# Cross-attention and ternary FFN on one core: host transposes, folded LayerNorm, exponent banks in pairs on half the array, keys placed by DMA

## What was changed

The host passes x, the context, all weights and the causal and padding masks transposed as well; the first LayerNorm becomes a centred Wq (the column mean taken off on the chip) and a factor in the projection's eviction. The exponent scores of two key heads go at once, each on 64 rows of the array, into two banks. The mask is put into a bank once; after the first head's exp, a second matmul takes the first head's scores off and adds the second head's (its stationary operand `KD` holds one head's keys negated above the other's). The keys are placed in their zeroed operand by four DMAs a batch. Weights become ternary by a rounding on GpSimd and a Sign on ScalarE. Quantised activations go through transposes as float16 codes. Every step of the schedule is dealt anew.

```diff
-            mm(dst, id_b[:, :], mask_k[:, b, :]..., start=True, stop=False)      # each of eight banks
-            mm(dst, KZ[:, bf, h, j, :], QA[:, bf, NR * h:NR * h + NR, :]..., start=False, stop=True)
+    def exp_scores(b, p):                          # p: four pairs of banks a batch
+        h = p // 2
+        if p == 0:
+            pe.wait_ge(m_land[b % 2], 16 * (b // 2 + 1))
+            pe.wait_ge(kd_ready, b + 1)
+        if 8 * b + 2 * p:
+            pe.wait_ge(exp_done, 8 * b + 2 * p)
+        if p % 2 == 0:
+            for n in range(2):
+                mm(ps_exp[:, n, :], id_b[:, :], mask_k[:, b, :]..., start=True, stop=False)
+        for n in range(2):
+            half = slice(2 * Q * n, 2 * Q * n + 2 * Q)
+            queries = QA[half, b % NBUF, NR * h:NR * h + NR, :]...
+            if p % 2 == 0:
+                mm(ps_exp[:, n, :], KZ[half, b % NBUF, h, 2 * n, :], queries, start=False, stop=True)
+            else:
+                mm(ps_exp[:, n, :], KD[half, b % NBUF, h, :], queries, start=False, stop=True, ...)
+    PAIR[t, i] = (b, p) for i, b, p in ((4, t - 1, 0), (6, t - 1, 1), (0, t - 2, 2), (2, t - 2, 3))
...
+    def turn_k(f):                                 # GpSimd; turn is -1, 1, -1, 1 by quarter of the partitions
+        g.tensor_scalar(KD[:, f % NBUF, :, :], kS[:, f % 2, :, :], turn[:, 0:1], None, ALU.mult)
...
-                for j in range(NJ):                # VectorE
-                    v.tensor_copy(KZ[rows, f % NBUF, :, j, :], bank[rows, :]...)
+                v.tensor_copy(kS[:, f % 2, :, :]..., a_h[:, 0:NHH * P])
+            def place_k(f):                        # DMA queue of SyncE
+                for j in range(NJ):
+                    sp.dma_start(KZ[rows, f % NBUF, :, j, :], kS[rows, f % 2, :, :])
...
-    v.tensor_scalar(xn[:, f % 2, :], X[:, f, :], mv1[:, f, 0:1], rs1[:, f:f + 1], ALU.subtract, ALU.mult)
-    T.transpose(bank[...], xn[...], id_f);  T.transpose(bank[...], C[...], id_f)      # and wq, wk, wv, wo
+    v.scalar_tensor_tensor(wqT, column sums of wq, -1.0 / H, wq_in, ALU.mult, ALU.add)
+    mm(ps_a[:, 0:H], XT[:, f, k, :], wqT[:, k, :], ...)
+    v.scalar_tensor_tensor(qf[:, f % 2, :], ps_a[:, 0:H], rs1[:, f:f + 1], bias_bc[:, 0:H], ALU.mult, ALU.add)
...
-    clip_w (VectorE), ternary_w (GpSimd), ternary_T (TensorE), evac_wT (ScalarE, VectorE)
+    a.activation(wquant(n), wraw(n), ACT.Sign, bias=neg_round[:, 0:1])                # ScalarE
...
-    half_max (GpSimd) before the transpose of the maxima; quant_x on VectorE
+    centre_x1, quant_x on GpSimd; x_scale on VectorE
...
-    g.tensor_tensor(hw[:, n % 2, 0:I], hh_[:, n % 2, 0:I], lnw_bc[:, 0:I], ALU.mult)  # GpSimd
+    the same for columns 0 to 768 on GpSimd, 768 to 1024 on VectorE
-    T.transpose(ps_pv[:, i // (IB // 2), col:col + P], hy[:, n % 2, P * i:P * i + P], id_f[:, :])
+    T.transpose(ps_pv[:, n % 2, :].bitcast(F16)[:, P * i:P * i + P], codes(hy[...]), id_h[:, :])
...
-    WARM = (4, 2, 4, 1)    # matmuls of constants at the start
+    WARM = (6, 4)
```

More of the change, by code:

```diff
@@ L38, with xattn_ffn @@
 MSCALE = 256.0
+CODE = 16896.0
 ROUND = 12582912.0
+STEP, ZERO = 512.0, -1536.0
 LN_EPS, RMS_EPS, QEPS = 1e-5, 1e-6, 1e-5
 QP = 127.0
-OFF = 3
 NBUF = 3
-def xattn_ffn(nc, x, ctx_in, causal, padding, wq, bq, wk, bk, wv, bv, wo, bo, wg, wu, wd, lnw, out):
+def xattn_ffn(nc, x, xT, cT, masks, padding, padT, wqT_in, wkvT_in, biases, woT_in, wgT_in, wuT_in, wdT_in, lnw, out):
     B, S, H = x.shape
-    I = wg.shape[0]
+    I = lnw.shape[0]
     KB = H // P
@@ L212, in xattn_ffn @@
         out_done = sem("out_done")
-        SLOTS = range(-2, B + 4)
-        b_use = {("xc", 1): 0, ("kt", 0): 1, ("proj", 1): 2, ("kt", 1): 3}
+        SLOTS = range(B + 4)
+        AT_STEP = {b: (b + 3, 2) for b in range(B)} | {B - 3: (B, 0), B - 2: (B, 6)}
+        O_STEP = {b: (b + 3, 5) for b in range(B)} | {B - 3: (B, 2), B - 2: (B + 1, 0)}
+        N_STEP = {b: (b + 2, 6) for b in range(B)} | {B - 2: (B, 4)}
+        RES_STEP = {b: (b + 3, 5) for b in range(B)} | {B - 3: (B, 3), B - 2: (B + 1, 1)}
@@ L218, in xattn_ffn @@
+        SCALE_STEP = {b: (b + 4, 0) for b in range(B)} | {B - 3: (B, 5), B - 2: (B + 1, 2)}
+        XY_STEP = {b: (b + 4, 1) for b in range(B)} | {B - 3: (B, 5), B - 2: (B + 1, 2)}
+        XQ_STEP = {b: (b + 4, 3) for b in range(B)} | {B - 4: (B, 1), B - 3: (B, 7), B - 2: (B + 1, 6)}
+        A_AT = {(-1, 0): ("proj", 0), (-1, 1): ("proj", 1)}
+        B_AT = {(-1, 0, 0): ("kv", 0), (-1, 1, 0): ("kt", 0)}
         for t in SLOTS:
-            for kind, b in (("m", t - 1), ("at", t - 3), ("o", t - 3), ("n", t - 2)):
+            for i, kind, b in ((2, "kt", t + 1), (4, "qt", t + 1), (6, "proj", t + 2)):
@@ L220, in xattn_ffn @@
                 if 0 <= b < B:
[L221 to L231, removed]
+                    A_AT[t, i] = (kind, b)
@@ L232, in xattn_ffn @@
+            if 0 <= t - 1 < B:
+                B_AT[t, 0, 0] = ("m", t - 1)
+        for b in range(B):
+            A_AT[XQ_STEP[b]] = ("xq", b)
+            B_AT[AT_STEP[b] + (1,)] = ("at", b)
+            B_AT[O_STEP[b] + (2,)] = ("o", b)
+            B_AT[N_STEP[b] + (3,)] = ("n", b)
         a_uses = {use: n for n, (_, use) in enumerate(sorted(A_AT.items()))}
-        FRONT_AT = {**A_AT, **B_AT}
+        b_uses = {use: n for n, (_, use) in enumerate(sorted(B_AT.items()))}
         def a_use(kind, f):
@@ L254, in w_slot, with wraw @@
-        def w_slot(n):
-            return WSLOT + (NWP - 1) * n // NWP
-        WSLOT = 2
+        NWP = 6
+        W_ROUND = {(t, i): n for n, (t, i) in enumerate(((2, 3), (2, 5), (3, 3), (3, 5), (4, 3), (4, 5)))}
+        W_SIGN = {(t, i): n for n, (t, i) in enumerate(((2, 5), (2, 7), (3, 5), (3, 7), (4, 5), (4, 7)))}
+        ABS_STEP = {(0, 5): 0, (0, 7): 1, (1, 1): 2}
+        WSUM_SLOT = 2
+        STATS_STEP = {(0, 5): 2, (0, 6): 3, (0, 7): 4, (1, 3): 5, (1, 5): 6, (1, 7): 7}
+        def wraw(n):
+            k, c = divmod(n, 2)
+            return (wg_raw, wu_raw, wd_raw)[k][:, WP * c:WP * c + WP]
@@ new lines, in wquant @@
+        def wquant(n):
+            k, c = divmod(n, 2)
+            return (wgT, wuT, wdT)[k][:, :, :].rearrange("p a b -> p (a b)")[:, WP * c:WP * c + WP]
+        PAIR = {}
+        for t in SLOTS:
+            for i, b, p in ((4, t - 1, 0), (6, t - 1, 1), (0, t - 2, 2), (2, t - 2, 3)):
+                if 0 <= b < B:
+                    PAIR[t, i] = (b, p)
+        PV_AT = {}
+        for t in SLOTS:
+            for i, b, h in ((1, t - 2, 0), (3, t - 2, 1)):
+                if 0 <= b < B:
+                    PV_AT[t, i] = (b, h)
@@ L267, in xattn_ffn @@
         PERIODS = range(B + 4)
+        WCOL = 768
         def tail(n):
@@ L304, in _ @@
-            sp.dma_start(lnw_bc[:, :], lnw.partition_broadcast(P)).then_inc(in_lnw, 16)
+            sp.dma_start(CT[:, 0, :, :], cT[:, 0, :, :]).then_inc(in_ct0, 16)
+            sp.dma_start(XT[:, 0, :, :], xT[:, 0, :, :]).then_inc(in_xt0, 16)
+            sp.dma_start(bias_bc[:, :], biases.partition_broadcast(P)).then_inc(in_bias, 16)
+            sp.dma_start(causal_u8[:, :, :], masks).then_inc(in_mask, 16)
+            sp.dma_start(padrow_u8[:, :, :], padding.partition_broadcast(P)).then_inc(in_mask, 16)
@@ L305, in _ @@
+            sp.dma_start(woT[:, :, :], woT_in).then_inc(in_wo, 16)
+            def place_k(f):
+                sp.wait_ge(a_free, a_use("kt", f) + 1)
+                if f >= NBUF:
+                    sp.wait_ge(exp_full, 8 * (f - NBUF) + 8)
+                for j in range(NJ):
+                    rows = slice(Q * j, Q * j + Q)
+                    sp.dma_start(KZ[rows, f % NBUF, :, j, :], kS[rows, f % 2, :, :]).then_inc(k_land[f % 2], 16)
             for b in range(B):
-                sp.wait_ge(b_free, b_use["m", b] + 1)
@@ L409, in step @@
-                if i == 3 and 0 <= t - 1 < B:
-                    residual_bias(t - 1)
-                if i == 3 and t == -1:
-                    norm1_scale(2)
-                for n in range(NWP):
-                    if i == 5 and w_slot(n) == t:
-                        round_w(n)
-                    if i == 5 and w_slot(n) == t - 1:
-                        ternary_w(n)
-                if i == 5 and 0 <= t - 3 < B:
-                    norm2_scale(t - 3)
-            norm1_scale(0)
+                if i == 0 and 0 <= t + 1 < B:
+                    split_k(t + 1)
@@ new lines, in step @@
+                for b in on(XY_STEP, t, i):
+                    quant_x(b)
+                if i == 1 and 0 <= t + 1 < B:
+                    split_q(t + 1, 0)
+                    split_q(t + 1, 1)
+                if i == 3 and 0 <= t + 1 < B:
+                    turn_k(t + 1)
+                if i == 5 and 0 <= t < B:
+                    residual_bias(t)
+                if i == 7 and t < 2:
+                    norm1_scale(*((2, 5), (5, 8))[t])
+                if i == 1 and t == 0:
+                    key_mask()
@@ L422, in _ @@
```

(227 more changed lines are left out.)

680 lines of the change are left out of this document (251 added, 429 removed).

## The computation

```python
def layer(x, ctx, causal, padding):
    n = layernorm(x)
    q, k, v = n @ Wq.T + bq, ctx @ Wk.T + bk, ctx @ Wv.T + bv     # q: 32 heads, k and v: 8
    scores = q . k / sqrt(8);  scores[causal | padding] = -inf
    x = x + (softmax(scores) @ v) @ Wo.T + bo
    n = layernorm(x)
    # bit_linear: activations rounded to 8 bits by row, weights rounded to -1, 0, 1
    h = silu(bit_linear(n, w_gate)) * bit_linear(n, w_up)         # 1024 wide
    return x + bit_linear(rms_norm(h, ln_weight), w_down)
```

## The kernel as it stood

| what | value |
|---|---|
| median of three runs | 180.68 us (179.61 to 182.2) |
| span of the profiled execution, first to last instruction (it has no time of its own beside that) | 177.5 us |
| busy: TensorE | 152.6 us (86%) |
| busy: VectorE | 136.9 us (77%) |
| busy: ScalarE | 101.8 us (57%) |
| busy: GpSimd | 90.7 us (51%) |
| TensorE busy between 42 and 80 us | 37.92 us of 38 |
| mean granted clock of TensorE | 0.98 of full speed |
| DMA traffic | 8.19 MB, nearly all of it in the first 30 us |

### One profiled run, no edit

How to read it: one execution, slowest core, us unless ns; L and a number is a source line. 1 busy time by engine, 2 the same in 40 slices (tenths; PEclk the granted TensorE clock), 3 DMA queues, 4 the chain that set the end, 5 groups by cost and what they waited for, 6 DMA issues and landing times.

```text
span 177.5 us, 2905 instructions
## 1 busy us (share of the span) xinstructions
PE 152.6 (86%) x926; PEld 83.6 (47%) x929; DVE 136.9 (77%) x341; ACT 101.8 (57%) x176; POOL 90.7 (51%) x177
## 2 busy tenths in 40 slices
PE   4786888999999999999997999989857595898572
PEld 0565525445455555564534455444434154475451
DVE  1697897965985988989979985936389979889922
ACT  2312668743763563564563476367775779599750
POOL 3652835429449518792491600401054896889710
PEclk9999999999999999999999999999999879699999
DMA  5789970000000000000000000000000000010011
GB/s 170 110 277 349 357 296 4 0 4 0 4 2 2 0 6 0 0 2 2 4 2 0 0 6 0 0 2 6 0 0 0 0 2 0 21 44 30 30 59 59
DMA packets 7678, 8.19 MB, mean 46 GB/s; under 512 B 1136, under 2 KB 7280, under 8 KB 7664
## 3 DMA queue, kind: packets, MB, share of 16 engines
q1 hardware_dynamic: 7232, 7.62, 13.8%
q10 hardware_dynamic: 432, 0.39, 0.7%
HBM read 6.90 MB, written 1.05 MB: 45 GB/s over the span
## 4 chain that ended last, share of the span: by engine, by line
PE 57%; DVE 22%; ACT 7%; issue 6%; POOL 5%; DMA 2%; DVEq 0%; POOLq 0%; ACTq 0%
PE ps_pv L966 8%; PE ps_max L939 7%; PE ps_exp L952 7%; PE ps_exp L953 6%; PE ps_max L940 6%; PE ps_b L926 4%; DVE wg_raw L787 3%; PE ps_max L1072 3%; PE ps_a L876 2%; PE ps_exp L1074 2%; DVE xn L714 2%; DVE xn L629 2%; DVE hmx L794 2%; DMA X<-in_x 2%; PE ps_b L1094 2%
## 5 line engine op out<-in xcount | busy, mean ns | idle before, releaser
L497 ACT ACTIVATE PT<-ps_exp 128x512 f32<-128x512 f32 x64 | 37.9, 595 | 27.8 <-PE ps_exp L953 27.8
L663 DVE TENSOR_REDUCE mx<-ps_max 128x4 f32<-128x512 f32 x64 | 43.0, 686 | 11.0 <-PE ps_max L940 10.4
L939 PE MATMUL ps_max<-mask_q,id_b 128*128 128x512 bf16 x64 | 24.5, 383 | 1.7 <-DVE mx L663 1.7
L952 PE MATMUL ps_exp<-mask_k,id_b 128*128 128x512 bf16 x64 | 24.3, 380 | 0.1
L953 PE MATMUL ps_exp<-QA,KZ 128*128 128x512 f16 x64 | 24.3, 379 | 0.0
L940 PE MATMUL ps_max<-KZ,QA 128*128 128x512 f16 x64 | 24.3, 379 | 0.0
L378 POOL TENSOR_SCALAR var<-mv 128x1 f32<-128x1 f32 x8 | 1.8, 223 | 35.7 <-DVE mv L709 35.7
L444 POOL TENSOR_TENSOR wu_raw<-wg_raw,lnw_bc 128x1024 f32<-128x1024 f32 (+1 forms) x8 | 17.8, 2223 | 2.8 <-DVE wg_raw L787 2.8
L966 PE MATMUL ps_pv<-PT,V 128*32 128x512 f32 x128 | 17.0, 605 | 0.5 <-ACT PT L497 0.5
L1072 PE MATMUL ps_max<-wgT,xqT 128*128 128x512 bf16 x29 | 10.6, 445 | 5.9 <-DVE wg_raw L787 5.7
L939 PEld LDWEIGHTS ps_max<-mask_q,id_b 128*128 128x128 bf16 x64 | 6.3, 98 | 15.8 <-issue 6.3
(11 more groups left out here) (168 smaller groups left out, 343.3 us busy)
## 6 DMA issues: line engine op xcount, KB each, us to landing
wg_raw<-in_L_ffn_w_gate SPq DMA_DIRECT2D x1, 1024.0 KB, 10.2
wu_raw<-in_L_ffn_w_up SPq DMA_DIRECT2D x1, 1024.0 KB, 11.7
wd_raw<-in_L_ffn_w_down SPq DMA_DIRECT2D x1, 1024.0 KB, 11.4
out<-Y SPq DMA_DIRECT2D x8, 128.0 KB, 1.7
X<-in_x SPq DMA_DIRECT2D x1, 768.0 KB, 8.4
C<-in_ctx SPq DMA_DIRECT2D x1, 768.0 KB, 10.2
lnw_bc<-in_L_ffn_ln_weight SPq DMA_DIRECT2D x1, 512.0 KB, 9.8
X<-in_x SPq DMA_DIRECT2D x2, 128.0 KB, 3.3
```

Source lines behind the costliest of these rows:

```text
L497: a.activation(PT[:, e % 8, :], ps_exp[:, e % 2, :], ACT.Exp, scale=SC).then_inc(exp_done, 1)
L663: v.reduce_max(mx[:, b % 2, :, pl], ps_max[:, n % 2, :].rearrange("p (j k) -> p j k", j=NJ), AX_X).then_inc(max_read, 1)
L939: mm(dst, id_b[:, :], mask_q[:, b, :].unsqueeze(1).to_broadcast([P, NJ, P]), start=True, stop=False)
L952: mm(dst, id_b[:, :], mask_k[:, b, :].unsqueeze(1).to_broadcast([P, NR, P]), start=True, stop=False)
```

## Measured

Run time went down by 4.8%.

The changed kernel takes 173.93 us in the median of four runs (171.41 to 177.58), against 180.66 us before; the ratio is 0.952, with an interval of 0.943 to 0.961. Forecast were 153 us, 143 to 166. The profiled execution took 173.1 us and spans 171.3 us.

What follows compares the result with a forecast made beforehand. The prediction took TensorE to set the pace from about 33 to 120 us. From 180.7 us it took 17 (attention), 6 (start) and 4 (after attention), giving 153.7; it predicted 153 us, range 143 to 166.

Steps and rivals of the forecast that it cites:

- 17 in attention: Attention: a batch falls to 10.9 us, 2.3 us off each of about 7.5 periods, 17 us in all.
- TensorE sets the pace of attention and keeps it: Attention: TensorE needs about 10.4 us a batch, each other engine 7 to 9 us, so TensorE stays the limit.
- the two exponent banks waiting on each other: Attention's exponent banks: matmul, two exponentials of 0.6 us, matmul wait in turn, so 10.9 us a batch is taken.
- Eight of the sixteen exponent slots of a batch go: Attention on TensorE: 8 masks become 4, 8 score matmuls cost 4 if half-array pairs overlap; 1.8 us a batch.
- The x and context transposes: Attention on TensorE: the x and context transposes give 0.45 us a batch.
- The start, 6 us: Ahead of batch 0's maxima, behind normalisation, transposes and split: weights and inputs arrive transposed, an estimated 6 us less.
- The FFN, 4 us: After attention: no ternary or float32 transposes and quantising on GpSimd save perhaps 4 us; ScalarE keeps some 4.4 us a tile.

## Review

### Why the forecast was wrong

The forecast took 27 us off: 6 at the start, 17 in attention (2.3 a batch, for 7.5 batches), 4 in the FFN. Measured were 6.7 us between the medians, 6.2 between the profiled spans. **The main cause of the measured gain is the mask matmul that two heads now share, about 1 us a batch on the engine that sets the pace: with a mask put back for every pair a batch took 13.15 us instead of 12.17, and the kernel ran at 0.989 (0.981 to 0.998) of the time before, where the change runs at 0.952 (0.943 to 0.961).** The FFN's first gate matmul came at 128.7 us in that kernel, against 121.8 with the change and 128.0 before. Nearly all else that the change saves was off the path, or given back at the next wait or to a lower clock.

- **TensorE sets the pace of attention and keeps it: right.** It is busy for 37.56 of 38 us between 42 and 80 us, and its value products chain on each other as before. The 0.5 us a batch that the forecast held for the two exponent banks waiting on each other did not appear: in these 38 us TensorE's only listed waits are two of 0.2 us, for VectorE.
- **Eight of the sixteen exponent slots of a batch go, 1.8 us, because the masks are shared and two half-array matmuls overlap: this step failed by half.** Four slots went, those of the masks, and a batch fell by 1.0 us instead of 2.3. A half-array pair of 512 columns takes 0.32 us against 0.43 for two full matmuls, so it does overlap; but it begins 0.31 us behind the full matmul ahead of it instead of 0.21, and its weight load does not run ahead as that of a full matmul does. Together 0.63 us, against 0.65. With a mask for every pair, half rows and full rows gave 13.15 and 13.11 us a batch and the same ratio, 0.989. The forecast took the four value products as proof that pairs overlap; those run four abreast through a stretch of 1.0 us. They too start 0.31 us behind the full matmul ahead of them (83.76, 84.07), but 0.1 us is a tenth of that stretch, and all that a pair saves (0.32 against 0.43). The Trainium skill (TensorEngine Tiling (Array Packing), Theoretical Speedup and Key Properties) promises up to twice the speed for 64 rows, and says that a change of tiling mode drains the engine. The trace agrees with both: 1.3 times within the pair, and 0.1 us lost going into it, with a weight load that starts only with the pair's first matmul.
- **The x and context transposes, 0.45 us a batch: taken off, but filled again.** The kernel with a mask for every pair no longer has them and still needs 13.15 us, beside 13.2 before. In their place a batch of the middle of attention now has two transposes of quantised activations, about 0.2 us, and TensorE waits about 0.4 us ahead of them for VectorE.
- **The start, 6 us: right in size, and then lost.** The first maximum matmul came 6.4 us earlier. But the keys of batch 1 now go by DMA, at a moment when 8 MB of input loads are under way, and these four DMAs of 16 KB took 7.46 us. Batch 1 started 13.7 us behind batch 0 instead of 8.1, TensorE idled for 3.8 us, and its granted clock then sank: 0.83 between 22 and 32 us. With the FFN's loads held back the same DMAs took 1.85 us. With the keys of batch 1 copied by ScalarE, batch 1 started at 21.25 us instead of 25.11, and the kernel at 168.0 us had a ratio of 0.936 (0.933 to 0.938). The forecast had no term for a DMA that the change itself puts into the busiest stretch of loading. The Trainium skill (DMA: Bandwidth & Descriptors, Issuing engines are not separate DMA queues) says that DMAs run on the same 16 engines and interleave whichever engine issued them; the trace agrees, as loads issued by ScalarE slowed keys issued by SyncE.
- **The FFN, 4 us: this step failed.** It counted on the transposes taken off TensorE and the quantising moved to GpSimd, and took ScalarE for the limit, with 4.4 us a tile. VectorE sets the pace, at 3.94 us a tile; and the listed durations of its instructions for one tile add up to about 4.0 us before and after, since the change gave it a quarter of the norm weights (0.42 us) for two small operations (0.41 us) that went to GpSimd. With half of the norm weights on VectorE, 0.26 us more there and 0.5 less on GpSimd, a tile took 4.21 us. The tiles do start over 30.6 us instead of 32.0, but from the last tile's first gate matmul to the last result there are now 16.3 us instead of 14.9. That loss is the clock's: it was 0.64 between 160 and 172 us, and in both kernels with a mask for every pair, which have the same FFN and kept the full clock there, this distance is 14.9 us (159.16 to 174.08 and 157.62 to 172.56). So at full clock the FFN would take about 45.5 us, an estimate from 30.6 and 14.9, against 46.9 before: 1.4 us gained of the 4 forecast. (The kernel before had its own half-clock stretches there, 141 to 144 and 151 to 154 us, whose price no run shows.) Why the clock fell is open. It did so after a stretch with TensorE busy for 5.7 of 10 us, but with half of the norm weights on VectorE it stayed full through one with 5.2 of 10 (140 to 150 us).
- **Lost between batch 7 and the FFN: 1.5 us, which the forecast did not have.** TensorE waited 0.6 and 1.5 us there for ScalarE and VectorE (112 to 114.5 us), and its granted clock between 110 and 120 us is 0.83. Which step of the new schedule makes these waits stays open.
- **The range, 143 to 166 us, was too narrow.** The terms were all taken at full size, and nothing was held back for a saving on one engine that meets the next wait.

### What to carry to other kernels

Price a half-array pair with its change-over: behind a full-array matmul, the two together took 0.63 us where three full matmuls need 0.65. Whether many pairs in a row would pay, no run here shows. Before a copy between engines becomes a DMA, look at what else the DMA engines carry at that moment: four DMAs of 16 KB took 1.85 us on quiet engines and 7.46 under the input loads. And in a pipeline of tiles, add up each engine's instructions for one tile before and after; moving work onto the engine that set the pace made a tile here longer, though the chain of waits named another. And before a stretch is called unchanged, look at the clock in it: here it hid about 1.4 us.

### What was not expected of the hardware

Two matmuls on 64 rows each, side by side, took 0.32 us for 512 columns and cost 0.10 us more on the way in. GpSimd needed 0.94 us to scale 256 float16 columns by a column of factors, and 1.26 us to centre and scale 256 float32 columns, for which VectorE had taken 0.74. And a kernel with less for TensorE to do ran with a lower granted clock: 0.946 over the span beside 0.981 before, at half in five places instead of two, the first of them right behind an idle stretch of 3.8 us.
